# Twenty filler matmuls ahead of a chunked delta-rule inverse left out, and a two-piece query product made in one piece

## The chip, the cores and the metric

One Trainium2 chip, eight cores, one sequence of the batch on each; no core talks to another. The time of a run is the device time of the slowest core, in microseconds.

## What is computed

One pre-norm block on `x` of shape (8, 256, 128). Cut to what matters (the weights' names as in the kernel):

```
h    = rmsnorm(layernorm(layernorm(x)))              # two statistics, then a third
q, k = l2norm(silu(causal_conv(h @ Wq))), l2norm(silu(causal_conv(h @ Wk)))
v    = silu(causal_conv(h @ Wv));  gate = h @ Wg
g    = -exp(A_log) * softplus(h @ Wa + dt_bias);  beta = sigmoid(h @ Wb)
for each step t, for each of 4 heads (state S is 32 x 64):
    S = S * exp(g_t);  S = S + k_t (v_t - k_t S) beta_t;  o_t = q_t S
x1   = layernorm(x) + (rmsnorm(o) * silu(gate)) @ Wo
x2   = x + gelu(layernorm(x1) @ W2 + b2) + x1
out  = x2 + fp4_linear(silu(gate') * up')            # a feed-forward of width 352 with
                                                     # block-16 FP4 rounding of inputs and weights
```

Each convolution has four taps along time. The recurrence is done in chunks of 32 steps, for which a triangular 32 x 32 matrix is inverted for every chunk and head.

## The kernel before

The program is written by hand for five engines with semaphores; on each engine the order is the order of the code. Tokens lie on the 128 partitions in two tiles (`NT = 2`), a tile holds four chunks of 32 tokens, and there are four heads.

The stretch around the change is the first 20 us. SyncE loads `x`, `masks`, `taps` and the late weights, ScalarE's queue loads `row_a` (the row vectors: layernorm gain and bias and so on), `w_kq` (key, query and gate columns) and `w_vg`.

- VectorE takes x's statistics (L871 to L878), then `xg = (x - mean) * ln1_g` (L881), which reads the gain from PSUM bank 6, so it waits for `ln_bc`. Then come the reciprocal square root and `h1` (L892).
- TensorE spreads `row_a` over the partitions with a product of one row (L608 for gain and bias, L609 for the rest), transposes `h1` (L615), multiplies it with the eight gate columns (L620), and transposes `hr`, h1 scaled by its rms (L625).
- ScalarE squares `h1` (L478), brings the transposed h1 to SBUF with its first tile (L481; VectorE has the second, L897), and brings the transposed `hr` to SBUF as `hT` in two pieces (L492). `hT` has three columns of zeros in front for the convolution.
- TensorE multiplies `w_kq` with `hT`: key, then query (L636), each of the 259 columns in two pieces, 131 and 128, where each piece waits for its piece of `hT`. These are f32, and each matmul stands in the trace as two instructions. Then come a gate product (L646) and two products on decay values (L653, L654).
- ScalarE applies the first tap of key and query (L496), VectorE the other three (L946). ScalarE then has silu of the key (L510), its squares (L512) and silu of the query (L514).
- TensorE sums the squares (L659), transposes k (L662), and forms k k and k q in blocks (L671). From there the inverse runs: rounds of small products on 32 x 32 blocks (`on_blocks`, L596), each written by VectorE or ScalarE for the next, with value-tap products (L643, 256 columns) and a second gate product between them.

Junk products: `keep_warm(n, b)` (L599 to L602) multiplies `idle`, a tile of bf16 zeros, with itself, 128 x 128 by 256 columns, into columns of a bank that nobody reads. It is called in nine places. Five stand ahead of the key product: `keep_warm(9, 4)` ahead of the spread of `row_a`, `keep_warm(5, 4)` behind it, and `keep_warm(2, 5)` each ahead of the gate columns' product, ahead of the transposes of `hr` and ahead of the key product (L605, L610, L617, L622, L626). Four come later, of 3, 14, 8 and 36 products (`KEEP`, and L782, L812, L838, L849).

Of the kernel before, what the change touches and what calls it, by code (L numbers as in the profile page):

```python
# [33 lines left out]
NCORES, T, D = 8, 256, 128  # L34
H, KD, VD = 4, 32, 64
CONV = 4
# [95 lines left out]
def program(nc, d):  # L132
    with ExitStack() as ctx:
# [3 lines left out]
        def sem(name):  # L137
            return ctx.enter_context(nc.semaphore(name))
# [177 lines left out]
        h1T_mm, h1T_ready, abs_ready, hT_mm, hT_ready, ab_mm, k_mm, q_mm, vg_mm = (sem(n) for n in ("h1T_mm", "h1T_ready", "abs_ready", "hT_mm", "hT_ready", "ab_mm", "k_mm", "q_mm", "vg_mm"))  # L316
# [271 lines left out]
        def _(pe):  # L588
# [10 lines left out]
            def keep_warm(n, b):  # L599

                for _ in range(n):
                    mm(bank[:, b, -JUNK:], idle[:, 0:P], idle[:, :], start=True, stop=True)  # L602

            pe.wait_ge(idle_ready, 1)
            keep_warm(9, 4)  # L605
            pe.wait_ge(ones_ready, 1)
            pe.wait_ge(row_a_in, 16)
            mm(bank[:, 6, 0:2 * D], ones_row[:, :], row_a[:, 0:2 * D], start=True, stop=True).then_inc(ln_bc, 1)  # L608
            mm(bank[:, 1, 0:N_REST], ones_row[:, :], row_a[:, REST:], start=True, stop=True).then_inc(rest_bc, 1)  # L609
            keep_warm(5, 4)  # L610
            pe.wait_ge(pool_steps, 2)
            pe.wait_ge(rest_ready, 1)
            for t in range(NT):
                pe.wait_ge(h1_ready, t + 1)
                nc.tensor.transpose(bank[:, t, 0:P], h1[:, t, :], ident).then_inc(h1T_mm, 1)  # L615
            pe.wait_ge(w_kq_in, 16)
            keep_warm(2, 5)  # L617
            for t in range(NT):
                pe.wait_ge(h1T_ready, t + 1)
                last = mm(bank[:, 4, t * 2 * H:(t + 1) * 2 * H], h1T[:, t * P:(t + 1) * P], w_kq[:, AB_AT:], start=True, stop=True)  # L620
            last.then_inc(ab_mm, 1)
            keep_warm(2, 5)  # L622
            for t in range(NT):
                pe.wait_ge(hr_ready, t + 1)
                nc.tensor.transpose(bank[:, t, 0:P], hr[:, t, :], ident).then_inc(hT_mm, 1)  # L625
            keep_warm(2, 5)  # L626
            now = hT[:, CONV - 1:]
            pe.wait_ge(padded, 1)

            halves = (slice(0, P + CONV - 1), slice(P + CONV - 1, T + CONV - 1))  # L630

            def key_product(i, w_at):
                b = KQ_BANKS[i]
                for t, cols in enumerate(halves):
                    pe.wait_ge(hT_ready, t + 1)
                    last = mm(bank[:, b, cols], w_kq[:, w_at:w_at + KEY], hT[:, cols], start=True, stop=True)  # L636
                return last

            key_product(0, K_AT).then_inc(k_mm, 1)
            key_product(1, Q_AT).then_inc(q_mm, 1)  # L640
            def value_tap(t, i):

# [637 lines left out]
```

## Time and profile before

| | us |
|---|---|
| median of 3 runs | 75.7 (74.7 to 76.03) |
| the profiled execution as a whole | 74.64 |
| its span, slowest core (core 0) | 72.6 |
| spans of the eight cores | 70.9 to 72.6 |
| TensorE busy on core 0 | 56.9 (78%) |
| junk products on core 0, all 81 | 14.0 |
| VectorE / ScalarE / GpSimd busy | 49.0 / 27.9 / 25.1 |

PE is TensorE's matmuls, PEld its weight loads, DVE VectorE, ACT ScalarE, POOL GpSimd, SP SyncE. A timeline row has the start, the time from the first start to the last end of the merged instructions, the engine, the line, the operation, what is written and read, the shape and the count; in brackets the idle time before it and what ended it. PEclk is the granted TensorE clock as a share of 2.4 GHz.

### The profile page before, as it was taken

How to read it: one execution, taken by the hardware profiler on the slowest of the kernel's cores; microseconds unless marked ns; L12 is line 12 of the kernel's file. 1: busy time of each engine (PE TensorE's matmuls, PEld its weight loads, DVE VectorE, ACT ScalarE, POOL GpSimd, SP SyncE). 2: the span in 40 equal slices, each digit the busy share in tenths (PEclk: the TensorE clock that was granted, in tenths of full speed). 3: DMA queues.
4: the chain of work that ended last, by engine and by line, in shares of the span. 5: the costliest groups of instructions: out<-in, count | busy, mean ns of one | idle time of the engine just before them, and what ended most of it. 6: DMA issues, size and time to landing. Idle time of an engine off the chain costs nothing.

```text
span 72.6 us, 2413 instructions; the slowest of 8 cores (70.9 to 72.6 us)
## 1 busy us (share of the span) xinstructions
PE 56.9 (78%) x1006; PEld 41.4 (57%) x1006; DVE 49.0 (67%) x195; ACT 27.9 (38%) x66; POOL 25.1 (35%) x47
## 2 busy tenths in 40 slices
PE   4999899589999987994529799999700999995370
PEld 3654579475977756972425487678300654883350
DVE  0196995989838895695597368347799408999530
ACT  0736936950360185233000441228999333000320
POOL 5740008802560014307979930664000000095000
PEclk9999999996599999999975555599995556999999
DMA  0948960000000000000000000000000000000002
GB/s 3 193 116 158 326 257 0 0 0 14 0 9 0 9 0 0 9 14 0 0 9 0 9 0 0 0 0 0 0 5 0 0 0 0 9 0 0 0 11 62
DMA packets 1165, 2.20 MB, mean 30 GB/s; under 512 B 129, under 2 KB 770, under 8 KB 1154
## 3 DMA queue, kind: packets, MB, share of 16 engines
q1 hardware_dynamic: 864, 1.64, 8.5%
q10 hardware_dynamic: 290, 0.40, 2.5%
q8 instruction: 8, 0.13, 0.8%
q14 instruction: 3, 0.02, 0.1%
HBM read 1.91 MB, written 0.13 MB: 28 GB/s over the span
## 4 chain that ended last, share of the span: by engine, by line
PE 41%; DVE 30%; ACT 14%; issue 5%; DMA 4%; POOL 3%; DVEq 0%
PE bank L643 7%; PE bank L596 6%; PE bank L602 5%; DMA x_sb<-x 4%; POOL w_xs L438 3%; PE bank L636 3%; PE bank L759 2%; PE bank L859 2%; PE bank L845 2%; DVE w_amax L1017 2%; PE bank L823 2%; ACT L573 2%; ACT L570 2%; ACT L562 2%; ACT L510 2%
## 5 line engine op out<-in xcount | busy, mean ns | idle before, releaser
L602 PE MATMUL bank<-idle 128*128 128x256 bf16 x81 | 14.0, 334 | 2.5 <-DVE idle L867 1.1
L602 PEld LDWEIGHTS bank<-idle 128*128 128x128 bf16 x81 | 9.2, 119 | 6.0 <-issue 1.1
L643 PE MATMUL bank<-wv_tap,hT 128*128 128x256 f32 x16 | 5.8, 488 | 0.0
L458 POOL TENSOR_TENSOR h_big<-h_xs,h_pw 128x352 f32<-128x352 f32 x1 | 0.9, 851 | 13.8 <-DVE h_pw L1169 13.8
L842 PE MATMUL bank<-ident_sb,yq 128*128 128x128 f32 x2 | 0.9, 462 | 3.7 <-ACT wdn L575 3.7
L643 PEld LDWEIGHTS bank<-wv_tap,hT 128*128 128x128 f32 x16 | 3.3, 231 | 0.6
L759 PE MATMUL bank<-state,p_t 32*32 32x64 f32 x40 | 2.2, 310 | 1.8 <-DVE state L1080 1.5
L585 ACT ACTIVATE hqT<-bank 128x384 f32<-128x384 f32 x2 | 1.0, 490 | 6.7 <-PE bank L854 6.7
L946 DVE SCALAR_TENSOR_TENSOR kq_conv<-bank,x_sb,kq_conv 128x256 f32<-128x256 f32 x6 | 2.8, 482 | 0.9 <-ACT kq_conv L496 0.8
L449 POOL TENSOR_TENSOR w_q<-w_r,w_scale 128x1152 f32<-128x1152 f32 x1 | 2.1, 2149 | 3.7 <-DVE og L1120 3.7
L544 ACT ACTIVATE xn<-x_sb,shift,r2x 128x128 f32<-128x128 f32 x2 | 0.9, 485 | 6.4 <-DVE shift L1090 6.4
L438 POOL TENSOR_TENSOR w_xs<-late_sb,w_inv 128x1152 f32<-128x1152 f32 x1 | 2.1, 2148 | 2.6 <-DVE w_inv L1063 2.6
L432 POOL TENSOR_TENSOR rhs<-vg,sc_klen 128x256 f32<-128x256 f32 x2 | 1.2, 612 | 5.3 <-DVE sc_klen L1035 5.3
L1227 DVE SCALAR_TENSOR_TENSOR hh<-bank,r,sg 128x352 f32<-128x352 f32 x2 | 1.2, 580 | 2.7 <-PE bank L846 2.7
L845 PE MATMUL bank<-wgu,yT 128*128 128x352 f32 x4 | 2.9, 834 | 0.0
L409 POOL TENSOR_TENSOR a_diag<-sc_a,masks_sb 128x256 f32<-128x256 f32 x1 | 0.6, 615 | 6.5 <-ACT sc_a L499 6.5
L767 PE MATMUL bank<-state,q_eff 32*32 32x64 f32 x48 | 2.7, 309 | 0.1
L842 PEld LDWEIGHTS bank<-ident_sb,yq 128*128 128x128 f32 x2 | 0.4, 184 | 4.2 <-DVE yq L1182 4.2
L759 PEld LDWEIGHTS bank<-state,p_t 32*32 32x32 f32 x40 | 1.0, 136 | 2.9 <-DVE state L1080 2.9
L776 PE MATMUL bank<-wk,ka 32*32 32x64 f32 x64 | 1.9, 240 | 0.8 <-issue 0.8
L854 PE MATMUL bank<-ident_sb,hq 128*128 128x128 f32 x6 | 1.1, 287 | 1.9 <-DVE hq L1182 1.2
L444 POOL TENSOR_TENSOR w_big<-w_xs,w_pw 128x1152 f32<-128x1152 f32 x1 | 2.4, 2363 | 0.4 <-DVE w_pw L1076 0.4
(271 smaller groups left out, 158.4 us busy)
## 6 DMA issues: line engine op xcount, KB each, us to landing
late_sb<-late SPq DMA_DIRECT2D x1, 768.0 KB, 9.2
taps_sb<-taps SPq DMA_DIRECT2D x1, 512.0 KB, 7.8
w_vg_sb<-w_vg ACTq DMA_DIRECT2D x1, 256.0 KB, 8.0
x_sb<-x SPq DMA_DIRECT2D x1, 133.5 KB, 2.6
w_kq_sb<-w_kq ACTq DMA_DIRECT2D x1, 132.0 KB, 3.4
out<-out_sb SPq DMA_DIRECT2D x2, 64.0 KB, 1.5
masks_sb<-masks SPq DMA_DIRECT2D x1, 64.0 KB, 2.9
row_a_sb<-row_a ACTq DMA_DIRECT2D x1, 1.8 KB
```

The lines of the kernel that those rows point to most:

```text
L438: pool.tensor_tensor(by_block(w_xs[:, :]), wf[:, :, :].rearrange("p c (g k) -> p (c g) k", k=BLOCK), spread(w_inv[:, :], BLOCK), ALU.mult) ...
L444: st.did(pool.tensor_tensor(w_big[:, :], w_xs[:, :], w_pw[:, :].bitcast(BF16), ALU.add))
L449: pool.tensor_tensor(w_q[:, :, :].rearrange("p c (g k) -> p (c g) k", k=BLOCK), by_block(w_r[:, :]), spread(w_scale[:, :], BLOCK), ALU.mul ...
L596: last = mm(out[r, h, :], left_t[r, t, h, :], right[r, t, h, :], start=True, stop=True, tile_position=(c * C, c * C))
L602: mm(bank[:, b, -JUNK:], idle[:, 0:P], idle[:, :], start=True, stop=True)
L636: last = mm(bank[:, b, cols], w_kq[:, w_at:w_at + KEY], hT[:, cols], start=True, stop=True)
L643: return mm(bank[:, VG_BANK + t, 0:HV], hT[:, t * P + i:t * P + i + P], wv_tap[:, i, :], start=(i == 0), stop=(i == CONV - 1))
L759: last = mm(bank[r, 4 + n % 2, 0:VD], p_t[r, n, :], s[r, :], start=True, stop=True, tile_position=(h * KD, h * KD))
L767: last = mm(bank[chunk_rows(c), h, t * VD:(t + 1) * VD], q_eff[r, n * C:(n + 1) * C], s[r, :], start=False, stop=True, tile_position=(h * ...
L776: last = mm(bank[r, h, t * VD:(t + 1) * VD], a_up[r, t, h, :], wk[r, t, h, 0:VD], start=(t == 0), stop=False, tile_position=(c * C, c * C) ...
L845: mm(bank[:, 2 + 2 * t, 0:FFN], yT[:, t, :], wgu[:, 0, :], start=True, stop=True).then_inc(gate_mm, 1)
L946: last = stt(kq_conv[:, i, :], bank[:, b, j:j + T], const[taps_of][:, j:j + 1], kq_conv[:, i, :], ALU.mult, ALU.add)
```

## The change

The five calls of `keep_warm` ahead of the key product go, 9 + 5 + 2 + 2 + 2 = 20 junk products. The later four calls (61 products) stay. The query product is made of all 259 columns at once, without a wait of its own; the key product ahead of it on TensorE has waited for both pieces of `hT`.

```
             pe.wait_ge(idle_ready, 1)
-            keep_warm(9, 4)
             pe.wait_ge(ones_ready, 1)
             pe.wait_ge(row_a_in, 16)
             mm(bank[:, 6, 0:2 * D], ones_row[:, :], row_a[:, 0:2 * D], start=True, stop=True).then_inc(ln_bc, 1)
             mm(bank[:, 1, 0:N_REST], ones_row[:, :], row_a[:, REST:], start=True, stop=True).then_inc(rest_bc, 1)
-            keep_warm(5, 4)
             pe.wait_ge(pool_steps, 2)
...
             pe.wait_ge(w_kq_in, 16)
-            keep_warm(2, 5)
             for t in range(NT):
...
             last.then_inc(ab_mm, 1)
-            keep_warm(2, 5)
             for t in range(NT):
                 pe.wait_ge(hr_ready, t + 1)
                 nc.tensor.transpose(bank[:, t, 0:P], hr[:, t, :], ident).then_inc(hT_mm, 1)
-            keep_warm(2, 5)
             now = hT[:, CONV - 1:]
...
             def key_product(i, w_at):
                 b = KQ_BANKS[i]
-                for t, cols in enumerate(halves):
-                    pe.wait_ge(hT_ready, t + 1)
+                for t, cols in enumerate(halves if i == 0 else (slice(0, T + CONV - 1),)):
+                    if i == 0:
+                        pe.wait_ge(hT_ready, t + 1)
                     last = mm(bank[:, b, cols], w_kq[:, w_at:w_at + KEY], hT[:, cols], start=True, stop=True)
                 return last
```

TensorE's order at the start of the program before (`idle` is the tile of zeros, `row_a_sb` the row vectors, `h` stands for h1):

```order
L587 UNCONDITIONAL_BRANCH
L602 MATMUL bank<-idle 128x256 x9
L608 MATMUL bank<-row_a_sb,ones_row 128x256
L609 MATMUL bank<-row_a_sb,ones_row 128x204
L602 MATMUL bank<-idle 128x256 x5
L615 MATMUL bank<-ident_sb,h 128x128 x2
L602 MATMUL bank<-idle 128x256 x2
L620 MATMUL bank<-w_kq_sb,h1T 128x8 x2
```

The same place of the changed program, whose lines are up to four lower:

```order
L587 UNCONDITIONAL_BRANCH
L607 MATMUL bank<-row_a_sb,ones_row 128x256
L608 MATMUL bank<-row_a_sb,ones_row 128x204
L613 MATMUL bank<-ident_sb,h 128x128 x2
L617 MATMUL bank<-w_kq_sb,h1T 128x8 x2
```

The spread of `row_a` is now TensorE's first product, and real products follow one another. The second place, before, from the transposes of hr to the first product of the decay values:

```order
L625 MATMUL bank<-ident_sb,hr 128x128 x2
L602 MATMUL bank<-idle 128x256 x2
L636 MATMUL bank<-hT,w_kq_sb 128x131
L636 MATMUL bank<-hT,w_kq_sb 128x128
L636 MATMUL bank<-hT,w_kq_sb 128x131
L636 MATMUL bank<-hT,w_kq_sb 128x128
L646 MATMUL bank<-w_vg_sb,hT 128x256
L653 MATMUL bank<-a_diag,chunk_ones_sb 128x256
```

And changed:

```order
L621 MATMUL bank<-ident_sb,hr 128x128 x2
L632 MATMUL bank<-hT,w_kq_sb 128x131
L632 MATMUL bank<-hT,w_kq_sb 128x128
L632 MATMUL bank<-hT,w_kq_sb 128x259
L642 MATMUL bank<-w_vg_sb,hT 128x256
L649 MATMUL bank<-a_diag,chunk_ones_sb 128x256
```

The key product stands right behind the transposes, and the query's two pieces are one of 259 columns. On the other engines only line numbers differ.

## Rows read from the trace of the kernel before

**Rows 1.** The page's slices, core 0: granted clock in tenths, 40 slices of the span

```profile
PEclk9999999996599999999975555599995556999999
```

**Rows 2.** The chain that ended last, core 0: start us, us, what

```profile
9.60 0.43 PE bank L602 x2
10.03 1.99 PE bank L636 x8
...
12.54 1.28 ACT L510
```

**Rows 3.** Timeline of core 0, 2.9 to 4.4 us, around the spread of row_a

```profile
3.10 0.50 PEld L608 LDWEIGHTS bank<-row_a_sb,ones_row 1*128 1x128 f32 x2 [0.41 <-issue]
...
3.69 0.63 PE L608 MATMUL bank<-row_a_sb,ones_row 1*128 1x256 f32 x1
...
4.13 0.17 DVE L877 TENSOR_SCALAR var<-mv 128x2 f32<-128x2 f32 x1
4.21 0.16 DVE L878 TENSOR_SCALAR var<-mv 128x2 f32<-128x2 f32 x1
...
4.35 0.35 DVE L881 SCALAR_TENSOR_TENSOR xg<-x_sb,mv,bank 128x128 f32<-128x128 f32 x1
```

**Rows 4.** Timeline of core 0, 5.7 to 7.2 us, from h1 to its gate product

```profile
5.70 0.34 DVE L892 SCALAR_TENSOR_TENSOR h<-xg,r2x,bank 128x128 f32<-128x128 f32 x1
...
6.16 0.18 PEld L615 LDWEIGHTS bank<-ident_sb,h 128*128 128x128 f32 x1 [0.47 <-issue]
...
6.74 0.37 ACT L481 ACTIVATE h1T<-bank,x_sb 128x128 f32<-128x128 f32 x1
...
7.16 0.29 PEld L620 LDWEIGHTS bank<-w_kq_sb,h1T 128*128 128x128 f32 x1 [0.36 <-ACT h1T L481]
```

**Rows 5.** Timeline of core 0, 8.9 to 11.7 us, from hr to the query product

```profile
8.91 0.69 PE L625 MATMUL bank<-ident_sb,hr 128*128 128x128 f32 x2 [0.29 <-DVE hr L913]
9.39 0.64 PE L602 MATMUL bank<-idle 128*128 128x256 bf16 x2
...
9.43 0.37 ACT L492 ACTIVATE hT<-bank,x_sb 128x128 f32<-128x128 f32 x1 [0.41 <-PE bank L625]
...
9.90 0.29 PEld L636 LDWEIGHTS bank<-hT,w_kq_sb 128*128 128x128 f32 x1 [0.36 <-issue]
...
11.37 0.64 PE L636 MATMUL bank<-hT,w_kq_sb 128*128 128x128 f32 x2
```

**Rows 6.** Windows, core 0, junk products only: stretch, its length, PE, PEld, PEclk, DMA

```profile
1.00:3.00 2.00, 1.93 (x9) 1.19 (x9) 1.00 0.53 142
43.00:46.40 3.40, 3.19 (x14) 2.03 (x14) 0.50 0.00 0
62.00:65.00 3.00, 3.00 (x30) 2.68 (x29) 1.00 0.02 5
```

**Rows 7.** Span and mean granted clock by core

```profile
core 0: 72.6 us, clock 0.859
core 1: 71.0 us, clock 0.928
```

**Rows 8.** Timeline of core 1, TensorE, first rounds of the inverse

```profile
16.41 1.13 PE L643 MATMUL bank<-wv_tap,hT 128*128 128x256 f32 x4
17.93 0.74 PE L596 MATMUL bank<-n_low,n_up 32*32 32x32 f32 x64 [0.38 <-DVE n_low L985]
...
19.66 1.10 PE L596 MATMUL bank<-en,n_low 32*32 32x64 f32 x64
```

**Rows 9.** Timeline of core 6, TensorE, the same place

```profile
16.72 2.07 PE L643 MATMUL bank<-wv_tap,hT 128*128 128x256 f32 x4
18.73 0.82 PE L596 MATMUL bank<-n_low,n_up 32*32 32x32 f32 x64
```

**Rows 10.** Timeline of core 0, TensorE, the same place

```profile
18.05 1.08 PE L596 MATMUL bank<-n_low,n_up 32*32 32x32 f32 x64
...
20.68 1.10 PE L596 MATMUL bank<-en,n_low 32*32 32x64 f32 x64
```

More of the change, by code:

```diff
@@ L604, in _ @@
             pe.wait_ge(idle_ready, 1)
-            keep_warm(9, 4)
             pe.wait_ge(ones_ready, 1)
@@ L609, in _ @@
             mm(bank[:, 1, 0:N_REST], ones_row[:, :], row_a[:, REST:], start=True, stop=True).then_inc(rest_bc, 1)
-            keep_warm(5, 4)
             pe.wait_ge(pool_steps, 2)
@@ L616, in _ @@
             pe.wait_ge(w_kq_in, 16)
-            keep_warm(2, 5)
             for t in range(NT):
@@ L621, in _ @@
             last.then_inc(ab_mm, 1)
-            keep_warm(2, 5)
             for t in range(NT):
@@ L625, in _ @@
                 nc.tensor.transpose(bank[:, t, 0:P], hr[:, t, :], ident).then_inc(hT_mm, 1)
-            keep_warm(2, 5)
             now = hT[:, CONV - 1:]
@@ L633, in key_product @@
                 b = KQ_BANKS[i]
-                for t, cols in enumerate(halves):
-                    pe.wait_ge(hT_ready, t + 1)
+                for t, cols in enumerate(halves if i == 0 else (slice(0, T + CONV - 1),)):
+                    if i == 0:
+                        pe.wait_ge(hT_ready, t + 1)
                     last = mm(bank[:, b, cols], w_kq[:, w_at:w_at + KEY], hT[:, cols], start=True, stop=True)
```

## The prediction, made before the changed kernel ran

> **What bounds the kernel now.** I read the page's slices first, then the chain of waits, then the timeline of the first 12 us, then the same stretch on three cores. TensorE is busy for most of the first slices [rows 1], but the chain up to the key product runs through VectorE and ScalarE; TensorE's own pieces begin to matter at 9.6 us, where the chain has two junk products (0.43 us), the key and query products (1.99 us), and, after ScalarE's first query tap, a 1.28 us table load [rows 2]. From 14.8 us the inverse starts, an alternation of small products and value-tap products on TensorE, and there the cores part: core 0 starts the second round of small products (the ones that read `en`) at 20.68 us, core 1 at 19.66 us [rows 8, 10]. That full microsecond is the clock, as the value taps below show. So two questions decide this change: which real work stands behind a junk product, and whether the junk buys clock.
>
> Of the clock the page must be read with care. It prints full speed from the start [rows 1], but nine junk products in the first 3 us take 1.93 us, 0.21 each, as slow as fourteen in a stretch whose granted clock is 0.50 (3.19 us, 0.23 each), while thirty at 1.00 take 3.00 us, 0.10 each [rows 6]. So TensorE begins at 1.2 GHz and the "9" of the first slices is no record of 2.4. It is still at 1.2 GHz in the query product: two instructions of 128 columns from 11.37 us last 0.64 us together, one about 0.42 with its tail, so they start 0.21 apart [rows 5]; core 1 later does 256 such columns in 1.13 / 4 = 0.28 us [rows 8], core 6 in 2.07 / 4 = 0.52 [rows 9]. The first rise comes between 11.6 us and 16.4 us, where core 1's value taps run at the full rate of 2.4 GHz; core 6 has its own at half.
>
> **The nine junk products at the start.** They end near 3.0 us and the first real product, the broadcast of `row_a`, has its weights at 3.10, with an idle time before it that the profile puts to issue, not to a transfer [rows 3, 6]. Without them it can start up to 0.9 us earlier. What of that is used is read on VectorE: the two `var` instructions start 0.08 us apart (4.13, 4.21), so the next, `xg`, could start at 4.29; it starts at 4.35, right behind the broadcast's end at 3.69 + 0.63 = 4.32 [rows 3]. Gain 0.06 us, and behind it stands x's own statistics, which nothing here moves. Ends: 0, if `xg` would not start before 4.35 anyway, and 0.06. I take 0.06, as the spacing is a row. All that follows up to the key product hangs on `xg` through VectorE and ScalarE, so it moves by the same.
>
> **The five, two and two in the middle.** The transposes of h1 have their weights at 6.16, after the first h1 piece ends at 5.70 + 0.34 = 6.04; ScalarE is next needed for h1T at 6.74, after its two squares, and the product that reads h1T has its weights at 7.16, 0.05 us behind 6.74 + 0.37 = 7.11 [rows 4]. TensorE was free each time. The transposes of hr wait for VectorE's hr by the row itself (8.91) [rows 5]. Gain 0: vector and scalar work hides all nine.
>
> **The two before the key product.** The chain counts them 0.43 us [rows 2], and this is the largest gain that the page seems to offer. They start at 9.39 and 9.60 and last 0.21 each in the array, to about 9.82. But the key product needs ScalarE's hT, whose first half ends at 9.43 + 0.37 = 9.80; its weights start at 9.90 [rows 5], 0.10 us later. With h1 the same hand-over took 6.16 - 6.04 = 0.12, and with h1T 0.05 [rows 4]. So by the first nothing is gained and by the second 0.05 us. The key product waits, like the h1 transposes, on two semaphores, so I take 0, and keep 0.05 as the end. The chain has the junk only because it takes the last thing on the engine.
>
> **The query product in one piece.** The same 259 columns, two instructions in place of four, and two weight loads fewer. Does a pass cost by the instruction or by the column? The eight instructions took 1.99 us [rows 2], 0.25 each for about 128 columns; core 6's value taps of 256 columns at the same clock took 2.07 us for four, 0.52 each [rows 9]. Twice the columns, twice the time: cost goes by the column. A load of 0.29 us [rows 5] lay beside a product already. So the piece costs 4 x 0.25 = 1.0 before and 2 x 0.52 = 1.04 now: ends -0.05 to +0.04 us, taken 0. If it did end earlier, the table load at 12.54 [rows 2] would move with it.
>
> **The sum.** 0.06 + 0 + 0 + 0 = 0.06 us less, ends about 0 and 0.16. The profiled execution has span 72.6 us [rows 7] and took 74.64 us as a whole, 2.0 around it: 74.58 by the sum. The runs shown have a median of 75.7, 1.1 above the profiled one, so I forecast 75.6 us. About 2% (1.5 us) is what a measurement of this kernel can tell from no change; the sum is far below.
>
> **The rivals.** First, slower: the junk was holding up activity, and without it the first rise comes later on some core, so the first round of the inverse runs at 1.2 GHz too. For it: the junk is much of TensorE's work before 9.9 us. Against it: nine, five, two, two and two products did not bring the rise before 11.6 us [rows 5, 6], and the block ahead of the rise (key, query, gates, a_diag) stays whole. Price: core 6, at half in the first round, starts the n_low products 18.73 - 17.93 = 0.80 us behind core 1 [rows 8, 9]; core 0, at half in the second, takes 20.68 - 18.05 = 2.63 against core 1's 19.66 - 17.93 = 1.73, 0.90 more [rows 8, 10]. Both on one core is 1.70 against the 1.02 that core 0 pays now: +0.68, 76.3 us. It decides at 77.2 only if the clock then stays low: a value product costs (2.07 - 1.13) / 2 = 0.47 us more at half, as long as TensorE ends the round last, so two or three further ones make +1.6 to +2.1, up to 77.7 us.
>
> The Trainium skill, "TensorE: Matmul & The Clock Gate", in "What's actually happening", says that the throttled state is the default and that activity releases it. By that rule leaving activity out can only delay the rise, and the price is that of the rival above. This case agrees that TensorE begins at 1.2 GHz (0.21 us a junk product); that twenty junk products bring the rise forward, no row shows.
>
> Second, faster by more: the fall after the first rise goes. Core 1, whose clock did not fall, ended at 71.0 us against 72.6 [rows 7], and was 1.02 us ahead when its `en` products began. Were a later rise to fall behind TensorE's idle time before 14.8 us on every core, that fall would not come: 75.6 - 1.0 = 74.6 us, and 74.1 if the rest of core 1's lead came too. Against: the block of real products that comes just before the rise is not moved.
>
> Third: the chain is right and the two junk products do hold the key product: 0.43 + 0.06, 75.2 us. Against: hT's own end at 9.80.
>
> Fourth, that the change does not do what it says, isn't a rival here: the order of TensorE's instructions shows the twenty gone.
>
> **How the numbers follow.** Forecast (within 0.2 us of no change) 0.70; later rise 0.16, of which 0.07 beyond 2%; no fall 0.08, of which half beyond 2% with the scatter of the runs; chain taken at its word 0.06. Faster by over 2% 0.04, slower by over 2% 0.07, within 0.89. The three runs shown spread by 1.3 us (74.7 to 76.03), more than the sum, so the range is mostly their spread with the near price of the first rival: 74.4 to 76.7.
>
> **What would show it.** `row_a`'s product near 2.2 us; `xg` near 4.29; key weights near 9.84, 0.06 earlier and no more; the query's two instructions some 0.43 us apart, its end near 11.95; the table load near 12.48; the inverse's first product near 14.78. Core by core, core 1's kind (no fall) and core 0's kind (one fall between 15 and 20.5 us) both appear again. The prediction is wrong if any core starts the `en` products after 21.2 us, if all start them before 20 us, or if the key weights start before 9.75 us.

## The result: slower, through a clock rise that comes late

The changed kernel took 76.63 us (median of 4 runs, 76.25 to 77.05); the kernel before, beside it on the same chip, 75.72 us (4 runs, 74.7 to 76.03). The ratio is 1.0239, 95% interval 1.0193 to 1.0286. The profiled execution took 76.42 us. The forecast was no change at 75.6 us; 76.63 lies inside the range of 74.4 to 76.7, but the kernel became slower. Whether by 2%, which the prediction took as the least that can be told from no change, the interval leaves open. The times of the kernel before fall into two clusters: of 30 executions measured with the first experiments 11 lie at 74.46 to 75.27 us and 19 at 75.89 to 76.37. The ratio leaves executions out in which cores ran slow, and then stands for the kernel before mostly on the lower cluster (76.63 / 1.0239 = 74.84), so medians of all executions, here 76.63 / 75.72 = 1.012, and the spans of all cores are given too.

The page after, of the slowest core, core 5; its clock slices answer to [rows 1], and the counts are the instructions of TensorE and of its weight loads:

```profile
span 74.4 us, 2370 instructions; the slowest of 8 cores (71.5 to 74.4 us)
...
PE 54.5 (73%) x984; PEld 40.1 (54%) x984; DVE 49.1 (66%) x195; ACT 28.0 (38%) x66; POOL 25.1 (34%) x47
...
PEclk9999999999999999999995556999995555999755
```

The dip of [rows 1] is gone from slices 10 and 11, and one could read that as a clock that never fell. It never rose. The row stands at full speed until the first change on record, and core 5's first change is a rise at 21.9 us; how fast TensorE really ran is read from how long its products take. First the spans:

```profile
core 0: 72.3 us, clock 0.882
core 1: 74.4 us, clock 0.876
core 2: 71.5 us, clock 0.881
core 3: 72.7 us, clock 0.906
core 4: 72.9 us, clock 0.905
core 5: 74.4 us, clock 0.877
core 6: 72.4 us, clock 0.906
core 7: 73.6 us, clock 0.884
```

Core 2 is faster than most cores before, cores 1 and 5 are 1.8 us slower than the slowest before [rows 7]. The timeline of core 5, TensorE, the inverse's first rounds, answers to [rows 8 to 10]:

```profile
14.47 0.99 PE L655 MATMUL bank<-head_sum_sb,ksq 128*128 128x4 f32 x4 [0.90 <-ACT ksq L512]
15.32 0.67 PE L658 MATMUL bank<-ident_sb,kq 128*128 128x128 f32 x2
15.92 1.10 PE L667 MATMUL bank<-kq 32*32 32x64 f32 x64
16.95 2.08 PE L639 MATMUL bank<-wv_tap,hT 128*128 128x256 f32 x4
18.95 1.08 PE L596 MATMUL bank<-n_low,n_up 32*32 32x32 f32 x64
19.96 2.08 PE L639 MATMUL bank<-wv_tap,hT 128*128 128x256 f32 x4
21.96 0.75 PE L596 MATMUL bank<-en,n_low 32*32 32x64 f32 x38
```

Four value-tap products take 2.08 us both times, as core 6's did at 1.2 GHz [rows 9]; core 1 before needed 1.13 [rows 8]. TensorE is at half speed through both rounds, and its `en` products start at 21.96 us, past the 21.2 that the prediction gave as the mark of its being wrong. Cores 1, 4 and 7 do the same: first rise at 21.9, 21.5 and 21.3 us, `en` products at 21.92, 21.74 and 21.65. Core 3 rises at 13.3 us and keeps it; cores 0, 2 and 6 rise at 11.9 to 12.8, fall at 15.3 to 16.2 and rise again by 19.6. Before, all eight cores of the profiled execution had their first rise between 12.1 and 14.4 us, and the last of them started its `en` products at 20.85.

The part ahead of the inverse became faster. The same core 5, where the rows answer to [rows 3, 5]:

```profile
2.44 1.19 PE L607 MATMUL bank<-row_a_sb,ones_row 1*128 1x256 f32 x2 [2.44 <-DMA row_a_sb<-row_a]
...
3.92 0.18 DVE L874 TENSOR_SCALAR var<-mv 128x2 f32<-128x2 f32 x1
3.99 0.34 DVE L877 SCALAR_TENSOR_TENSOR xg<-x_sb,mv,bank 128x128 f32<-128x128 f32 x1
...
9.06 0.63 ACT L492 ACTIVATE hT<-bank,x_sb 128x128 f32<-128x128 f32 x2 [0.42 <-PE bank L621]
9.54 0.50 PEld L632 LDWEIGHTS bank<-hT,w_kq_sb 128*128 128x128 f32 x2 [0.62 <-issue]
9.57 0.56 PE L632 MATMUL bank<-hT,w_kq_sb 128*128 128x131 f32 x1 [0.34 <-ACT hT L492]
...
11.00 0.64 PE L632 MATMUL bank<-hT,w_kq_sb 128*128 128x259 f32 x1
```

`xg` starts at 3.99 us instead of 4.35, and the key product's weights at 9.54 instead of 9.90. Both are 0.36 earlier, so the whole prelude moved as one. That too is a mark that the prediction set for being wrong: key weights before 9.75 us.

### The profile page after: what moved, and what is told of

Read it like the earlier page. It is cut to its first block, busy times and chain, and to the rows that moved or that the text cites. A ratio compares the mean times of both kernels' runs of the same rounds, so it can differ in the third digit from the quotient of the medians.

```text
span 74.4 us, 2370 instructions; the slowest of 8 cores (71.5 to 74.4 us)
## 1 busy us (share of the span) xinstructions
PE 54.5 (73%) x984; PEld 40.1 (54%) x984; DVE 49.1 (66%) x195; ACT 28.0 (38%) x66; POOL 25.1 (34%) x47
## 4 chain that ended last, share of the span: by engine, by line
PE 37%; DVE 34%; ACT 15%; issue 5%; DMA 3%; POOL 3%; DVEq 0%
PE bank L639 7%; PE bank L596 6%; PE bank L855 3%; DMA x_sb<-x 3%; POOL w_xs L438 3%; PE bank L632 3%; PE bank L755 2%; PE bank L841 2%; DVE h_xs L1158 2%; DVE w_amax L1013 2%; ACT L573 2%; ACT L570 2%; ACT L562 2%; ACT L510 2%; DVE w_pw L1070 2%
## 5 line engine op out<-in xcount | busy, mean ns | idle before, releaser
L602 PE MATMUL bank<-idle 128*128 128x256 bf16 x61 | 8.1, 289 | 0.9 <-DVE ub L1142 0.5
L602 PEld LDWEIGHTS bank<-idle 128*128 128x128 bf16 x61 | 6.3, 105 | 3.0 <-DVE ub L1142 0.8
L639 PE MATMUL bank<-wv_tap,hT 128*128 128x256 f32 x16 | 6.6, 540 | 0.0
L607 PE MATMUL bank<-row_a_sb,ones_row 1*128 1x256 f32 x2 | 1.2, 692 | 2.4 <-DMA row_a_sb<-row_a 2.4
L841 PE MATMUL bank<-wgu,yT 128*128 128x352 f32 x4 | 2.9, 834 | 0.0
L842 PE MATMUL bank<-wgu,yT 128*128 128x352 f32 x4 | 2.8, 794 | 0.0
L855 PE MATMUL bank<-wdn,hqT 128*128 128x128 f32 x12 | 2.6, 402 | 0.0
```

The source lines that it names most:

```text
L639: return mm(bank[:, VG_BANK + t, 0:HV], hT[:, t * P + i:t * P + i + P], wv_tap[:, i, :], start=(i == 0), stop=(i == CONV - 1))
L841: mm(bank[:, 2 + 2 * t, 0:FFN], yT[:, t, :], wgu[:, 0, :], start=True, stop=True).then_inc(gate_mm, 1)
L842: mm(bank[:, 3 + 2 * t, 0:FFN], yT[:, t, :], wgu[:, 1, :], start=True, stop=True).then_inc(up_mm, 1)
L855: last = mm(bank[:, 6 + t, 0:D], hqT[:, t, c, :], wdn[:, c, :], start=(c == 0), stop=(c == WCH - 1))
```

## The experiments

"A late core" below is one whose `en` products start after 21.4 us in the profiled execution. The prediction and the expectations say 21.2; by that mark f2 has two more, at 21.24 and 21.36, whose x landed late and whose clock rose in time, at 14.0 and 13.1 us. In the table the last column counts, over all executions of a kernel, the cores with a span of 73.4 us or more. It stands in for late cores where there is no profile: of the 112 cores profiled here and in the two kernels themselves, 20 are late, 16 of these have such a span, and no other core has. "Pairs" are the three `keep_warm(2, 5)`.

```
kernel              median us (n)  range            late cores  spans >= 73.4
after               76.63 (4)      76.25 to 77.05   4 of 8      12 of 32
e1_query_only       76.14 (10)     74.70 to 76.45   1 of 8      12 of 80
e2_first14_out      75.68 (10)     75.29 to 76.32   0 of 8      17 of 80
e3_last6_out        76.56 (11)     75.92 to 76.82   3 of 8      31 of 88
e4_before_again     75.90 (10)     74.53 to 76.17   1 of 8       8 of 80
 before beside      76.02 (30)     74.46 to 76.37               34 of 240
f1_after_padded     76.49 (10)     75.41 to 76.84   5 of 8      23 of 80
f2_first14_padded   75.67 (4)      74.66 to 76.35   1 of 8       6 of 32
f3_gap_filled       75.34 (4)      73.82 to 76.09   1 of 8       2 of 32
f4_padded_gap       73.84 (5)      73.52 to 74.05   0 of 8       0 of 40
 before beside      75.99 (13)     75.00 to 76.27               12 of 104
g1_one_pair_back    76.72 (4)      76.09 to 76.83   3 of 8      16 of 32
g2_three_pairs_back 75.62 (6)      75.20 to 76.55   0 of 8       9 of 48
g3_unpadded_gap     73.53 (4)      73.33 to 74.74   0 of 8       0 of 32
g4_best_one_piece   73.77 (4)      73.30 to 75.27   1 of 8       0 of 32
 before beside      76.12 (7)      74.55 to 76.18                7 of 56
```

No edit among these changes what is computed: junk products write columns that nothing reads. Edits are against the kernel before unless another is named.

**e1_query_only: the query product in one piece, nothing else.**

```
-                for t, cols in enumerate(halves):
-                    pe.wait_ge(hT_ready, t + 1)
+                for t, cols in enumerate(halves if i == 0 else (slice(0, T + CONV - 1),)):
+                    if i == 0:
+                        pe.wait_ge(hT_ready, t + 1)
```

> The kernel before with the query product in one piece, all junk kept. Theory A (the junk products taken out cost clock on some cores): ratio 1.00 within 0.5%, key weights at 9.90 us, no core begins its en products after 21.2 us. Theory B (the one-piece query product is what costs, as a denser or sparser stretch for the clock): ratio about 1.02, and some cores begin their en products at 21.6 to 22.0 us as in the changed kernel.

Measured: ratio 1.0009 (0.9908 to 1.0109), and spans of 73.4 or more as seldom as before (15% against 14%). The piece costs and gains nothing that can be measured. The profile has one late core, core 3, with `en` products at 22.22 us, which alone would have spoken for theory B; e4 below shows that the kernel before has such cores too.

**e2_first14_out: the nine and the five out.**

```
-            keep_warm(9, 4)
...
-            keep_warm(5, 4)
```

> The kernel before without the nine and the five junk products, the three pairs kept. Theory A in its narrow form (only the junk of the last 3 us before the key product counts for the clock): the gain of the prelude stays (xg at 3.9 to 4.15 us, key weights 0.2 to 0.45 us earlier than 9.90), no core begins its en products after 21.2 us, ratio 0.994 to 1.000. Theory A in its wide form (all junk counts): some cores begin them at 21.3 to 22 us, ratio 1.015 to 1.025. Theory C (the earlier prelude itself does the harm, since real work lies otherwise against the clock's decisions): the same late starts, ratio 1.01 to 1.025.

Measured: median 75.68, 0.34 below before; the ratio, 1.0126 (1.0065 to 1.0187), is taken against the lower cluster (75.68 / 1.0126 = 74.74). No late core; `xg` starts at 3.87 to 4.1 us on most. So the fourteen in front are not what carries the rise. But the best run is 75.29 where before reaches 74.46. On cores 0, 1, 5 and 7 the `en` products, which start early, at 19.2 to 19.3 us, are cut in two. Core 5, TensorE:

```profile
18.79 0.59 PE L641 MATMUL bank<-wv_tap,hT 128*128 128x256 f32 x2
19.31 0.85 PE L596 MATMUL bank<-en,n_low 32*32 32x64 f32 x42
21.24 0.47 PE L596 MATMUL bank<-en,n_low 32*32 32x64 f32 x18 [1.08 <-issue]
```

1.08 us in which the engine waited for nothing that the profile shows.

**e3_last6_out: the three pairs out.**

```
-            keep_warm(2, 5)
...
-            keep_warm(2, 5)
...
-            keep_warm(2, 5)
```

> The kernel before without the three pairs of junk products, the nine and the five kept. Theory A, narrow form: key weights stay at 9.90 us, some cores begin their en products at 21.6 to 22.3 us, ratio 1.02 to 1.03 (the loss without the gain of the prelude). Wide form: part of the loss, 1.005 to 1.015. Theory C: ratio 1.00, no late starts.

Measured: median 76.56, 0.54 above before; no ratio came of it. Three late cores of eight; core 0, TensorE, at 1.2 GHz in both rounds like core 5 of the changed kernel:

```profile
17.61 2.07 PE L640 MATMUL bank<-wv_tap,hT 128*128 128x256 f32 x4
19.61 1.08 PE L596 MATMUL bank<-n_low,n_up 32*32 32x32 f32 x64
20.62 1.72 PE L640 MATMUL bank<-wv_tap,hT 128*128 128x256 f32 x4
22.27 0.93 PE L596 MATMUL bank<-en,n_low 32*32 32x64 f32 x52
```

31 of 88 spans are of 73.4 us or more, against 34 of 240. Six junk products, which stood between 6.6 and 10.0 us, are enough to bring back the changed kernel's time.

**e4_before_again: the kernel before, profiled once more.**

> The kernel before unchanged, for a second look at its eight cores. Theory A: xg at 4.35 us or later on every core, however early x lands, and again no core whose en products begin after 21.2 us. Theory D (late rises are scatter that both kernels have): some core begins them after 21.2 us here too.

Measured: 75.90 us, and one late core: core 2 rises at 11.4 us, falls at 14.9 and rises again only at 21.7; `en` products at 21.83, span 74.0. The kernel before has such cores too, in some executions. They make its upper cluster: of its 50 executions beside the experiments the 34 with a core of 73.4 us or more are the slow ones. The changed kernel, e3, f1 and g1 have one in 29 of 29.

**f1_after_padded: the changed kernel with 20 tiny products in front,** so that TensorE has about as many instructions as before, and nearly no work in them.

```
+            def pad(n, b):
+                for _ in range(n):
+                    mm(bank[0:C, b, -1:], idle[0:C, 0:C], idle[0:C, 0:1], start=True, stop=True, tile_position=(0, 0))
...
+            pad(20, 4)
```

> The changed kernel with twenty products of one column on 32 rows in front, that is with TensorE's old count of instructions (but for the query's pair) and hardly any work in them. Theory A (junk work carries the clock): as the changed kernel, some cores whose en products begin after 21.2 us, spans of 73 to 74.5 us there, ratio of medians 1.005 to 1.015. Theory E (the count alone matters: instructions are fetched in blocks, and forty fewer move the second fetch from 16.9 to 18.5 us, so that the fastest cores stand still for about 1 us in their en products): no stop of over 0.5 us in the en products of any core, and if E carries the whole loss, ratio of medians 0.993 to 1.000.

Measured: 76.49 us, ratio 1.0093 (1.003 to 1.0157); median 0.50 above before. Five late cores, one of them (core 0) with `w_vg` 0.54 us late, and no stop amid the `en` products on any core, though only core 1 started them before 20 us (19.49), as the cores that stop in e2 do. The number of instructions does not bring back the clock. That the tiny products do nothing for it in the place of the three pairs was not tried; they stood in front.

**f2_first14_padded: e2 with `pad(14, 4)` in front.**

```
-            keep_warm(9, 4)
+            pad(14, 4)
...
-            keep_warm(5, 4)
```

> The kernel before with fourteen products of one column in place of the nine and the five junk products, the three pairs kept. Theories A and E together: xg at 3.9 to 4.2 us, no stop in the en products, en products of the fastest core near 19.2 us, few cores late (after 21.2 us, no more often than in the kernel before), median 0.3 to 0.5 us below before. Without E: the stop of 0.8 to 1.1 us of the fast cores stays as in the kernel with the fourteen left out.

Measured: 75.67 us (4 runs, 74.66 to 76.35), ratio 0.9893 (0.9769 to 1.0018). No stop amid the `en` products; one late core, whose first rise came at 21.0 us. Again only one core, core 1 at 19.74 us, ran the `en` products before 20 us. The median is e2's. The best run, 74.66, is 0.63 below e2's best; four runs don't settle more.

**f3_gap_filled: five junk products in TensorE's idle time before the inverse,** behind the `a_dec` product.

```
                 mm(bank[:, 4, NT * H * C:NT * H * C + NT * H], const["chunk_first"], col(a_dec), start=True, stop=True).then_inc(a_mm, 1)
+            keep_warm(5, 5)
```

> The kernel before with five more junk products behind the decay products, in TensorE's idle time from 13.7 to 14.8 us. Theory A, carried further: the fall of the clock between 14.9 and 17 us goes on all or nearly all cores, their en products begin at 19.7 us instead of 20.6, spans come down to 71 to 72 us, ratio of medians 0.975 to 0.99. If idle time is not what lets the clock fall, the fall stays and the ratio is 1.00.

Measured: 75.34 us (4 runs, 73.82 to 76.09), ratio 0.981 (0.9664 to 0.9955). The fall at 15 to 17 us is gone on seven of eight cores, whose `en` products start by 20.24 us. The eighth, core 0, TensorE:

```profile
13.01 1.22 PE L646 MATMUL bank<-w_vg_sb,hT 128*128 128x256 f32 x2 [1.00 <-DMA w_vg_sb<-w_vg]
14.03 1.06 PE L653 MATMUL bank<-a_diag,chunk_ones_sb 128*128 128x256 f32 x2
14.88 0.43 PE L654 MATMUL bank<-sc_a,chunk_first_sb 128*128 128x8 f32 x2
15.16 1.23 PE L602 MATMUL bank<-idle 128*128 128x256 bf16 x5
16.18 0.85 PE L660 MATMUL bank<-head_sum_sb,ksq 128*128 128x4 f32 x4
```

Its `w_vg` landed a microsecond late, the clock was still at half, and the five junk products, no longer in a gap, held the inverse's first product for a further 16.18 - 15.16 = 1.02 us. That is the filler's risk.

**f4_padded_gap: the fourteen out and nine tiny products in front; three junk products instead of two ahead of the hr transposes; five in the gap.**

```
-            keep_warm(9, 4)
+            pad(9, 4)
...
-            keep_warm(5, 4)
...
-            keep_warm(2, 5)
+            keep_warm(3, 5)
...
+            keep_warm(5, 5)
```

> Everything at once: nine one-column products in front in place of the fourteen junk products, three junk products instead of two ahead of the transposes of hr, the pairs beside, and five junk products in the idle time before 14.8 us. Theories A and E: prelude 0.2 to 0.45 us earlier, no fall before 17 us, no stop in the en products, median 1.0 to 1.8 us below before. It is the candidate that should beat both kernels.

Measured: 73.84 us (5 runs, 73.52 to 74.05), ratio 0.972 (0.9636 to 0.9803). No late core, no fall before 28 us on any, spans 70.4 to 71.8. Core 2, the slowest, TensorE:

```profile
13.22 0.71 PE L602 MATMUL bank<-idle 128*128 128x256 bf16 x5
14.70 0.58 PE L664 MATMUL bank<-head_sum_sb,ksq 128*128 128x4 f32 x4 [0.78 <-ACT ksq L512]
...
16.27 1.13 PE L647 MATMUL bank<-wv_tap,hT 128*128 128x256 f32 x4
17.81 0.74 PE L596 MATMUL bank<-n_low,n_up 32*32 32x32 f32 x64 [0.41 <-DVE n_low L990]
18.48 1.13 PE L647 MATMUL bank<-wv_tap,hT 128*128 128x256 f32 x4
19.54 1.10 PE L596 MATMUL bank<-en,n_low 32*32 32x64 f32 x64
```

Both rounds run at 2.4 GHz, and from 14.70 to 19.54 us it is 4.84 us, where core 5 of the changed kernel takes 21.96 - 14.47 = 7.49.

**g1_one_pair_back: the changed kernel with one pair again, right before the key product.**

```
+            keep_warm(2, 5)
             now = hT[:, CONV - 1:]
```

> The changed kernel with the pair of junk products ahead of the key product put back. They fit into TensorE's wait for hT, so they cost no time. Theory A in its narrowest form (the junk directly ahead of the key product carries the rise): late cores (en products after 21.2 us) fall from one in two to one in eight, median 0.7 to 1.0 us below the changed kernel's. If activity further back counts as well: about one in four remain late, median 0.2 to 0.5 us below it.

Measured: 76.72 us, ratio 1.0221 (1.009 to 1.0352), three late cores of eight, of which core 2 had its `w_vg` 0.96 us late, and 16 of 32 spans at 73.4 or more. That pair alone doesn't do it.

**g2_three_pairs_back: the changed kernel with all three pairs again,** ahead of the products that read h1T, of the hr transposes and of the key product.

```
             pe.wait_ge(w_kq_in, 16)
+            keep_warm(2, 5)
...
             last.then_inc(ab_mm, 1)
+            keep_warm(2, 5)
...
+            keep_warm(2, 5)
             now = hT[:, CONV - 1:]
```

> The changed kernel with all three pairs put back. Theory A: late cores one in eight or fewer, as in the kernel before and in the one without the fourteen; median 75.5 to 75.9 us, below before by 0.1 to 0.5. It has 28 instructions fewer than before on TensorE, so by theory E the fast cores still stop for 0.8 to 1.1 us in their en products.

Measured: 75.62 us against a median of 76.12 beside it, ratio 1.0133 (0.9921 to 1.0345), again against the lower cluster; no late core. Its runs look like e2's, from which it differs by the query piece alone: best 75.20, and a stop of 0.79 us amid core 0's `en` products.

**g3_unpadded_gap: f4 without the nine tiny products.**

```
-            pad(9, 4)
```

> The fastest kernel so far without its nine one-column products. Theory E: the second fetch moves to about 18.5 us, cores stop for 0.8 to 1.1 us in their en products, and as here no core is late, all eight are fast enough to be caught: median 0.5 to 1.0 us above the fastest kernel's 73.84. If the count of instructions does not matter: 73.8.

Measured: 73.53 us (4 runs, 73.33 to 74.74), ratio 0.9803 (0.9678 to 0.9928). The stop was expected to come back and did not: with its fillers TensorE has 998 products, and a count of that size has no stop there (the last section has the counts). The version needs no tiny products.

**g4_best_one_piece: f4 with the query product in one piece and `pad(10, 4)`.**

> The fastest kernel so far with the query product in one piece, and ten one-column products instead of nine. The piece costs by its columns, so nothing changes: median within 0.3 us of 73.84, ratio to before 0.970 to 0.975.

Measured: 73.77 us (4 runs, 73.30 to 75.27), ratio 0.9824 (0.9671 to 0.9976). The highest run is the profiled one, with one late core, core 2: again `w_vg` landed late, the gates started at 12.29 us and the five junk products, at half speed (1.23 us), ended behind the time at which the inverse could start; its first product came at 15.46, `en` at 21.66. The query in one piece again makes no difference.

## Why the prediction was wrong

**The step that failed: "Against it: nine, five, two, two and two products did not bring the rise before 11.6 us".** The sentence is true and no argument. The junk need not bring the rise before 11.6; it is enough that with it the rise comes at 12 to 14 us and without it, on some cores, at 21. The other half of that sentence, "and the block ahead of the rise (key, query, gates, a_diag) stays whole", fell with it: the same key, query, gate and decay products stand in the changed kernel, and cores 1, 4, 5 and 7 came through them without a rise. In profiles with all three pairs (before, e1, e2, e4, f2, f3, f4, g2, g3, g4) 5 of 80 cores are late, two of these with a late `w_vg`; with none (after, e3, f1) 12 of 24, one with a late `w_vg`; with one (g1) 3 of 8, again one with it. As f3, f4, g3 and g4 have filler in the gap too, the plain comparison is before, e1, e2, e4, f2 and g2, with 3 of 48. Without the pairs all 12 late cores had no rise before 20 us; of these 3 two had none, and the third, in e4, rose, fell and rose again at 21.7. e2 and e3 divide the twenty: fourteen out, none late; six out, three late in the profile, and over all executions 31 of 88 spans of 73.4 us or more where before has 53 of 400. What carries the rise is the filler between 6.6 and 10 us, just ahead of the real block. Whether the pairs work by their place or their sum was not separated further.

The Trainium skill, "TensorE: Matmul & The Clock Gate", "What's actually happening", as cited, has activity release the throttled state, so that leaving some out can only delay the rise. e3 bears that out, with three late cores of eight.

The rival of the later rise was given 0.16 and deserved the most. I had weighed it by one execution in which all eight cores rose in time, though at moments 2.3 us apart (12.1 to 14.4), and why a core rises when it does was not known. The 13% of cores (53 of 400) that the runs of the kernel before beside the experiments show could not be seen in it, but the three times shown, 74.7 to 76.03, already spread wider than the five of f4, none of whose profiled cores is late (73.52 to 74.05). That the median fell inside the range is luck: the range was mostly the spread of those three runs, which by the later runs is that of executions with and without a late core, and of late cores the forecast knew nothing.

**The price of that rival, +0.68 us, was mis-sized.** At equal starts it is more than twice that. Core 5 after takes 18.95 - 14.47 = 4.48 us to the `n_low` products, core 1 before 17.93 - 14.85 = 3.08: the first round costs 1.40, not the 0.80 read from core 6, whose clock was at half only in its later part. The second takes 21.96 - 18.95 = 3.01 against 1.73: 1.28, not the 0.90 read from core 0, which rose at 20.2 us, midway. 2.68 in all, less the 1.02 paid by core 0 already, is +1.66. Of that 0.37 is given back by the earlier prelude, and core 5 stands 21.96 - 20.68 = 1.28 us behind core 0 before. Its span is 1.8 above core 0's; the rest comes behind the inverse and differs by core (core 4, with `en` products only 0.22 us earlier, ended at 72.9), with later changes of the clock, which I did not take apart. The median rose by 0.91 against the runs beside it and 0.61 against the 30 of the first experiments, as before had late cores in two thirds of its executions anyway. The rival's 76.3 was near the truth by two errors that cancel: too small a price, added to a median that already held such executions.

**The prelude: 0.06 us forecast, 0.22 to 0.47 measured** (key product at 9.47 to 9.72 us after, 9.94 on core 0 before). The mechanism was right, the term mis-sized, as I read it only on core 0, the slowest of the profile, whose x was late. Core 3 before, the same place as [rows 3]:

```profile
3.76 0.17 DVE L877 TENSOR_SCALAR var<-mv 128x2 f32<-128x2 f32 x1
3.84 0.16 DVE L878 TENSOR_SCALAR var<-mv 128x2 f32<-128x2 f32 x1
4.36 0.35 DVE L881 SCALAR_TENSOR_TENSOR xg<-x_sb,mv,bank 128x128 f32<-128x128 f32 x1 [0.36 <-PE bank L608]
```

There `xg` could have started at 3.92 and waited 0.44 us for the spread of `row_a`, which the nine junk products held. e2 shows the gain without the loss of the pairs.

**What held.** The five, two and two in the middle gained 0: after, TensorE still waits for `h`, `h1T` and `hr`. The two before the key product gained 0: the weights stand 9.54 - 9.06 = 0.48 us behind the start of ScalarE's hT, before 9.90 - 9.43 = 0.47 [rows 5], so the chain's 0.43 was no gain, and the third rival fell. The query piece gained 0: from the key product's weights at 9.54 to the query's end at 11.00 + 0.64 it is 2.10 us, before from 9.90 to 11.37 + 0.64 2.11 [rows 5], and e1's ratio is 1.0009. The second rival, the fall gone, came true on core 3 alone, and four slower cores hid it.

## What to carry to other kernels

A product whose result nobody reads may still hold the clock of what follows, and then its price stands far from it: take out the filler that a real product waits for (here the first fourteen, or at least the nine), and keep what stands just ahead of a dense block. Read such an effect on every core and in several executions, as a run ends with its slowest core and one late core in eight sets the time: before trusting one profile, see whether the times cluster. Where idle time stands between two dense blocks, junk in it can keep the clock up (f4 and g3 beat both kernels, 73.84 and 73.53 us against 75.99 and 76.12 beside them), at the risk that a late transfer turns the gap into a queue.

## What the runs showed of the hardware

**TensorE can stop beside a late transfer of instructions.** Core 3 of the changed kernel, the only one that kept its clock, TensorE:

```profile
18.16 1.13 PE L639 MATMUL bank<-wv_tap,hT 128*128 128x256 f32 x4
19.22 0.91 PE L596 MATMUL bank<-en,n_low 32*32 32x64 f32 x49
21.12 0.42 PE L596 MATMUL bank<-en,n_low 32*32 32x64 f32 x15 [0.99 <-issue]
```

All inputs were there, and 49 of 64 done. The DMA view of the same core, 16.5 to 18.2 us and then 18.2 to 20.2 us:

```profile
q14 instruction: 1, 0.01, 1.9%
...
q8 instruction: 1, 0.02, 3.1%
```

Before, on core 1, the 0.02 MB of q8 lie in the first of these stretches, beside q14's, and none in the second:

```profile
q8 instruction: 1, 0.02, 5.3%
q14 instruction: 1, 0.01, 1.5%
```

The time of this transfer goes with the number of products, though not on every core. With 998 or more (g3 998, e3 1000, e1 and f1 1004, before, f2 and g4 1006, f4 1007, f3 1011) it starts at 16.2 to 18.1 us on 79 of 80 cores; with 992 or fewer (after 984, g1 986, g2 990, e2 992) at 18.2 to 19.5 us on 22 of 32 and at 16.6 to 17.8 on the rest. Of these 22 all six that started their `en` products before 20 us stopped there for 0.8 to 1.1 us; of the other 16 one, core 2 of g2, stood for 0.25 us. With 998 or more none stopped, though all 16 cores of f4 and g3 started them before 20 us. In the changed kernel it hits core 3, which ended at 72.7 and would not have set the time. In e2, where no core of the profile is late, it hits cores 0, 1, 5 and 7; three of them end at 73.1 to 73.2 us and set the time together with core 2, whose x was late (73.2), which is the likely reason why e2's best run is no better than 75.29. That the transfer and the stop are cause and effect rests on these coincidences; what decides when the transfer is asked for was not tried apart.

**The spread between cores begins with the transfers.** `xg` starts between 3.90 and 4.14 us in the changed kernel, up to 4.67 on cores of g1 and up to 5.17 on one of f2, by the time at which x lands; TensorE waits for `w_vg` for 1.00 us on one core of f3, 0.96 on one of g1, 0.54 on one of f1 and 0.39 on one of g4, and all four are late cores.
